# A new stage order for all five engines in both halves of a two-layer graph network

## The diff under test

Only the strings change. In the first block the bias splits `P3`, the load and split of the first projection weights (`P5-0`), the conversion `P4` and the temperature work `P1-0`, `P1-1` get other places, SyncE issues its loads in another order, and many compute stages are exchanged with neighbours. In the second block the places of `X`, `Fe`, `De`, `Xs`, `Sa`, `Z` and others differ. No stage is added or removed.

```diff
 FIRST_ORDER = {
-    "tensor": """Hot-12 Hot-1 Hot-1 K1 A3 A4 A6 Hot-7 A7 A8 Hot-6 P0-0 Hot-8 Hot-3 A14 A15 Hot-2 H-0 A3' H-1 Y-0 H-2 Y-1 A18 H-3
-        A4' A19 H-4 A6' Y-2 Y-3 A7' A8' H-5 Y-4 H-6 Y-5 A14' H-7 A15' Y-6 H-8 Y-7 H-0' Y-8 A18' H-1' Y-0' A19' H-2' C3
-        Y-1' H-3' C4 H-4' Y-2' H-5' C6 Y-3' Y-4' H-6' C8 Y-5' H-7' Y-6' H-8' Y-7' C12 Y-8'""",
-    "scalar": """K0 A3 E6 A6 A7 A10 A14 A15 A16 H-0 A3' P3-0 H-1 H-2 M0 A18 H-3 H-4 P3-1 E6' A6' P6-0 A7' P5-0 P5-1 A10' H-5 H-6
-        A14' P3-2 H-7 A15' P2-0 A16' H-8 H-0' A18' P6-1 H-1' H-2' P4-0 C3 M0' H-3' H-4' C6 P5-2 H-5' P5-3 C7 H-6' C8
-        H-7' H-8' P6-2 C12 P6-3""",
-    "gpsimd": """P1-0 P1-1 P1-2 P1-3 K0 A1 W-0 P0-0 A12 A1' P1-4 W-1 W-2 W-3 W-4 W-5 W-6 A12' P1-5 W-7 W-8 P5-0 P5-1 P6-0 P6-1
-        P0-1 C1 P5-2 P4-0 P5-3 Z0 C10 P6-2 P6-3""",
-    "vector": """K0 A0 A1 A2 A4 K1 A5 W-0 W-1 A7 A9 A11 B11 A12 P1-0 P1-1 A13 W-2 A0' A15 A16 A1' A17 A2' L-0 P3-0 R-0 W-3 L-1
-        R-1 L-2 C4 P1-2 A4' W-4 L-3 M2 A5' T-0 T-1 P3-1 W-5 W-6 T-2 L-4 A7' T-3 A9' A11' B11' A12' W-7 L-5 P1-4 A13' W-8
-        L-6 T-4 T-5 L-7 A16' A15' A17' T-6 R-0' L-8 R-1' T-7 L-0' T-8 C0 C1 L-1' P2-0 C2 M2' T-0' L-2' L-3' T-1' C5 L-4'
-        T-2' T-3' L-5' P1-3 C7 T-4' L-6' T-5' C9 L-7' C10 T-6' C11 L-8' C12 T-7' T-8'""",
-    "sync": """K0 K1 W-0 W-1 K2 K3 P6-0 W-2 P1-0 P6-1 P0-0 P5-0 W-3 P5-1 W-4 W-5 W-6 W-7 W-8 P6-2 P7-0 P1-1 P5-2 P5-3 P6-3""",
+    "tensor": """Hot-12 K1 Hot-1 Hot-1 A3 A4 A6 Hot-7 A7 A8 P0-0 Hot-6 Hot-8 Hot-3 A14 A15 Hot-2 H-0 A3' H-1 Y-0 H-2 A4' A18 H-3
+        Y-1 A19 H-4 A6' Y-2 Y-3 A7' A8' H-5 Y-4 A14' H-6 A15' Y-5 H-7 Y-6 H-8 Y-7 H-0' Y-8 A18' H-1' Y-0' H-2' A19' H-3'
+        Y-1' H-4' C3 Y-2' H-5' C4 Y-3' C6 Y-4' C8 H-6' Y-5' H-7' Y-6' H-8' C12 Y-7' Y-8'""",
+    "scalar": """K0 A3 P3-0 E6 A6 A7 A10 A14 P5-0 A15 A16 P3-1 H-0 H-1 A3' H-2 A18 M0 H-3 H-4 A6' E6' P2-0 A7' P6-0 P5-1 A10' H-5
+        A14' P5-2 H-6 A15' H-7 A16' H-8 H-0' P6-1 H-1' A18' H-2' H-3' P5-3 H-4' M0' C3 H-5' C6 C7 P6-2 C8 H-6' H-7' H-8'
+        P3-2 C12 P6-3 P4-0""",
+    "gpsimd": """P1-0 P1-1 P1-2 P1-3 K0 A1 P0-0 P1-4 W-0 W-1 P1-5 A12 A1' W-2 W-3 W-4 P5-0 W-5 W-6 A12' W-7 P6-0 W-8 P6-1 P5-1
+        P5-2 P0-1 C1 P5-3 C10 Z0 P6-2 P6-3 P4-0""",
+    "vector": """K0 A0 A1 A2 K1 A4 A5 P3-0 W-0 W-1 A7 A9 A11 B11 A12 A13 A0' P1-0 A15 A16 A17 A1' P1-1 A2' W-2 L-0 R-0 W-3 L-1
+        A4' R-1 L-2 W-4 A5' L-3 M2 T-0 T-1 P1-2 W-5 L-4 W-6 P1-4 T-2 T-3 A7' A9' A11' B11' A12' P2-0 A13' L-5 W-7 T-4
+        L-6 A16' A15' W-8 L-7 T-5 A17' T-6 R-0' L-8 R-1' L-0' T-7 T-8 C0 L-1' C1 L-2' C2 M2' T-0' L-3' L-4' T-1' T-2' C4
+        C5 L-5' C7 T-3' T-4' C9 C10 L-6' P3-1 C11 P1-3 L-7' T-5' T-6' L-8' C12 T-7' T-8'""",
+    "sync": """K0 K2 K1 W-0 W-1 P5-0 W-2 K3 P1-0 P0-0 W-3 W-4 P5-1 W-5 P6-0 P6-1 W-6 W-7 P5-2 W-8 P6-2 P5-3 P6-3 P7-0 P1-1""",
 }
...
 LAST_ORDER = {
-    "tensor": """Fa-0 Fa-1 Fa-2 Fb-0 C3' C4' Fc-0 Fb-1 Fa-3 Ft-0 C6' Fc-1 Ft-1 C8' Fb-2 Ft-2 Fc-2 Fb-3 C12' Fc-3 Fa-0' DT Fa-1'
-        X-0 Ft-3 Fa-2' Fb-0' X-1 Fb-1' X-2 Ft-0' Fc-0' X-3 X-4 Ft-1' Fa-3' DA Fb-2' Sm-0 Sx-0 Fc-1' Sx-1 Ft-2' Sm-1 Sx-2
-        Sx-3 Sm-2 Fb-3' Z-0 Ft-3' Fc-2' Z-1 Sa-0 Fc-3' Z-2 Sm-3 Sa-1 Sb-0 X-0' Z-3 Sb-1 Sc-0 Sa-2 DT' X-1' Sc-1 Sd-0
-        X-2' Se-0 Sb-2 X-3' Sa-3 Sc-2 X-4' Sd-1 DA' Sg-0 Sd-2 Se-1 Sx-0' Sm-0' Sb-3 Sx-1' Sx-2' Sa-0' Sm-1' Sc-3 Z-0'
-        Sd-3 Se-2 Sg-1 Se-3 Sg-2 Sa-1' Sx-3' Sg-3 Sm-2' Sb-0' Z-1' Sa-2' Sb-1' Sc-0' Z-2' Sc-1' Sd-0' Sm-3' Sa-3' Sb-2'
-        Se-0' Sd-1' Sg-0' Sc-2' Z-3' Sb-3' Se-1' Sd-2' Sc-3' Sg-1' Se-2' Sd-3' Sg-2' Se-3' Sg-3'""",
-    "scalar": """Fa-0 Fe-0 Fe-1 Fa-1 C3' Fa-2 Fc-0 Fe-2 C6' Fa-3 Ft-0 C7' Fe-3 Ft-1 Fc-1 C8' Ft-2 Fc-2 C12' Fc-3 Fa-0' Fe-0' DT
-        Fe-1' Fa-1' X-0 Ft-3 Xs-0 Fa-2' X-1 De X-2 Ft-0' Fe-2' Fc-0' Xs-1 Xs-2 X-3 X-4 Ft-1' Xs-3 DA Xs-4 Fa-3' Fe-3'
-        Sx-0 Sx-1 Ft-2' Sx-2 Sx-3 Fc-1' Ft-3' Fc-2' Z-0 Z-1 Fc-3' Z-2 X-0' Z-3 Sq-0 Sc-0 DT' Xs-0' Sc-1 Sq-1 X-1' Sd-0
-        X-2' Se-0 Xs-1' Sc-2 Xs-2' X-3' De' X-4' Sd-1 Xs-3' DA' Xs-4' Sq-2 Sx-0' Sx-1' Se-1 Sx-2' Sq-3 Sd-2 Sc-3 Sd-3
-        Se-2 Se-3 Z-0' Sx-3' Sq-0' Z-1' Sc-0' Sc-1' Sd-0' Z-2' Sq-1' Se-0' Sc-2' Sd-1' Z-3' Sq-2' Se-1' Sq-3' Sc-3'
-        Sd-2' Se-2' Sd-3' Se-3'""",
-    "gpsimd": """C1' Fe-0 Fe-1 Fe-2 Fe-3 C10' Fe-0' Fe-1' Pd-0 Fe-2' Fe-3' Sb-0 Pd-1 Sb-1 Pd-2 Pd-3 Sq-0 Sb-2 Sb-3 Sq-1 Sq-2 Sq-3
-        Sb-0' Pd-0' Pd-1' Pd-2' Sb-1' Pd-3' Sb-2' Sq-0' Sb-3' Sq-1' Sq-2' Sq-3'""",
-    "vector": """C0' C1' Fa-0 Wz-0 C2' C4' Fa-1 Fe-0 Wz-1 Fe-1 Fb-0 Fa-2 C5' Fc-0 Fb-1 Fa-3 C7' Fe-2 Fe-3 Fb-2 C9' Fc-1 C10' C11'
-        Fc-2 Fb-3 C12' Fc-3 Fa-0' DT Fa-1' D1 Fe-0' Fe-1' X-0 Fb-0' D2 Fb-1' X-1 Fa-2' X-2 Fe-2' Fc-0' D3 X-3 X-4 Fa-3'
-        Fb-2' Sm-0 Fe-3' Sm-1 Sm-2 Fc-1' Fb-3' Fc-2' Sa-0 Fc-3' Sm-3 Sa-1 Sy-0 Sy-1 X-0' DT' Sc-0 Sa-2 Sc-1 D1' X-1'
-        X-2' Sy-2 D2' Sc-2 X-3' D3' X-4' Sg-0 Sa-3 Sm-0' Sy-3 Sm-1' Sc-3 Sa-0' Sg-1 Sg-2 Sg-3 Sa-1' Sy-0' Sm-2' Sy-1'
-        Sc-0' Sa-2' Sc-1' Sm-3' Sa-3' Sy-2' Sg-0' Sc-2' Sy-3' Sc-3' Sg-1' Sg-2' Sg-3'""",
+    "tensor": """Fa-0 Fa-1 Fa-2 C3' Fb-0 Fb-1 C4' Fc-0 Ft-0 C6' Ft-1 Fa-3 Fb-2 C8' Ft-2 Fc-1 Fb-3 Fc-2 Ft-3 C12' Fc-3 Fa-0' DT
+        X-0 Fa-1' X-1 Fa-2' Fb-0' X-2 X-3 Fb-1' Fc-0' X-4 Ft-0' Fa-3' DA Ft-1' Fc-1' Sx-0 Sm-0 Sx-1 Fb-2' Sx-2 Sm-1
+        Ft-2' Z-0 Fb-3' Fc-2' Sm-2 Sx-3 Ft-3' Fc-3' Sm-3 Sa-0 Z-1 Sa-1 Z-2 Sb-0 X-0' Sa-2 Sb-1 Sc-0 DT' Z-3 Sc-1 Sd-0
+        Sa-3 Sb-2 X-1' Se-0 X-2' Sc-2 Sg-0 Sd-1 Sb-3 X-3' X-4' DA' Se-1 Sd-2 Sm-0' Sc-3 Sx-0' Sg-1 Sx-1' Sa-0' Se-2 Sd-3
+        Sg-2 Sa-1' Se-3 Sx-2' Sm-1' Sg-3 Z-0' Sb-0' Sx-3' Sa-2' Sm-2' Z-1' Sb-1' Sc-0' Sm-3' Z-2' Z-3' Sc-1' Sd-0' Sb-2'
+        Se-0' Sa-3' Sc-2' Sg-0' Sd-1' Sb-3' Se-1' Sd-2' Sc-3' Sg-1' Sd-3' Se-2' Se-3' Sg-2' Sg-3'""",
+    "scalar": """Fe-0 Fa-0 Fa-1 Fe-1 Fa-2 C3' Fe-2 Fc-0 Ft-0 C6' Ft-1 C7' Fe-3 C8' Fa-3 Ft-2 Fc-1 Fc-2 C12' Fc-3 Fe-0' DT Ft-3
+        Fa-0' Fa-1' X-0 Fe-1' X-1 Fa-2' De Xs-0 Xs-1 X-2 X-3 Fe-2' Fc-0' Xs-2 X-4 Ft-0' Fa-3' Xs-3 Xs-4 DA Ft-1' Sx-0
+        Sx-1 Fe-3' Sx-2 Ft-2' Fc-1' Fc-2' Sx-3 Ft-3' Z-0 Fc-3' Z-1 Z-2 X-0' Sc-0 Sq-0 Z-3 Xs-0' DT' Sd-0 Sc-1 Sq-1 X-1'
+        Se-0 Sc-2 Sq-2 X-2' De' Xs-1' Xs-2' X-3' Sd-1 X-4' Xs-3' DA' Xs-4' Se-1 Sq-3 Sc-3 Sx-0' Sd-2 Sx-1' Se-2 Sd-3
+        Se-3 Sx-2' Z-0' Sx-3' Z-1' Sq-0' Sc-0' Sc-1' Sd-0' Z-2' Se-0' Sq-1' Sq-2' Sc-2' Sd-1' Z-3' Se-1' Sq-3' Sc-3'
+        Sd-2' Sd-3' Se-2' Se-3'""",
+    "gpsimd": """C1' Fe-0 Fe-1 Fe-2 Fe-3 C10' Fe-0' Pd-0 Pd-1 Fe-1' Fe-2' Fe-3' Sb-0 Sb-1 Sb-2 Pd-2 Sq-0 Pd-3 Pd-0' Sb-3 Sq-1
+        Sq-2 Sb-0' Pd-1' Sq-3 Pd-2' Sb-1' Sq-0' Pd-3' Sb-2' Sb-3' Sq-1' Sq-2' Sq-3'""",
+    "vector": """C0' C1' Fa-0 C2' Wz-0 Fa-1 Fe-0 Wz-1 Fe-1 Fb-0 C4' Fa-2 Fb-1 C5' Fe-2 Fc-0 C7' Fa-3 Fb-2 Fe-3 C9' Fc-1 C10' Fb-3
+        C11' Fc-2 C12' Fc-3 Fa-0' DT D1 Fe-0' Fa-1' X-0 D2 X-1 Fe-1' Fb-0' Fa-2' X-2 Fb-1' Fc-0' D3 X-3 X-4 Fe-2' Fa-3'
+        Sm-0 Fb-2' Sm-1 Fe-3' Fc-1' Fb-3' Fc-2' Sm-2 Sm-3 Sa-0 Fc-3' Sa-1 Sy-0 Sy-1 Sc-0 X-0' DT' Sa-2 D1' Sy-2 Sc-1
+        Sa-3 D2' Sg-0 X-1' Sc-2 X-2' D3' X-3' X-4' Sy-3 Sc-3 Sg-1 Sm-0' Sa-0' Sg-2 Sg-3 Sm-1' Sa-1' Sy-0' Sm-2' Sa-2'
+        Sy-1' Sm-3' Sc-0' Sc-1' Sy-2' Sa-3' Sg-0' Sc-2' Sy-3' Sc-3' Sg-1' Sg-2' Sg-3'""",
     "sync": """Cs DA Cs' DA' Sg-0 Sg-1 Sg-2 Sg-3 Sg-0' Sg-1' Sg-2' Sg-3'""",
 }
```

## The computation

```python
x = x + elu(attention(layernorm(x), adj, W0))            # graph attention, layer 0        (stages A)
x = x + shared_ffn(h) + sum_top2(mask_e * ffn_e(h))      # 8 experts + 1 shared, gelu      (H, L, Y, T)
x = x + gelu(attention(layernorm(x), adj.T, W1))         # graph attention, layer 1        (stages C)
# layer 1 ffn: soft assignment of nodes to 64 slices, a bidirectional state-space scan on the slices, and back
fx, xm = h @ W_fx.T + b, h @ W_x.T + b
sw = softmax((xm @ W_slice.T + b_slice) / temp)          # Fa, Fe
st = (sw.T @ fx) / (sw.sum() + 1e-5)                     # Fb
z, xBC, dt = split(st @ in_w.T)                          # Z, X, DT
x_, B, C = split(silu(causal_conv3(xBC)))                # X, Xs
y = scan_forward(...) + scan_backward(...) + x_ * D      # D1..D3, DA, Sm, Sa, Sb
x = x + (sw @ (rmsnorm(y * silu(z)) @ out_w.T)) @ out_w2.T + out_b    # Sc, Sd, Se, Sg
```

## Where the time went without the edit

| | |
|---|---|
| time before | 326.89 us (325.92 to 327.64) |
| the profiled execution, its own time | 324.1 us |
| its span, slowest core (all cores) | 322.4 us (318.8 to 322.4) |
| TensorE busy | 285.7 us (89%) |
| VectorE busy | 244.1 us (76%) |
| ScalarE busy | 204.0 us (63%) |
| GpSimd busy | 100.6 us (31%) |
| the chain that ended last | PE 31%, DVE 12%, issue 5% of the span |

### Profiler output for the unedited kernel

The page is one execution under the profiler, slowest core; times in us unless marked ns, Lnnn a source line. Parts: engine busy times, 40 slices in busy tenths (PEclk is TensorE's granted clock), DMA queues, the critical chain, the costliest instruction groups (busy, mean ns, idle before and its releaser), DMA issues.

```text
span 322.4 us, 7410 instructions; the slowest of 8 cores (318.8 to 322.4 us)
## 1 busy us (share of the span) xinstructions
PE 285.7 (89%) x2857; PEld 188.7 (59%) x2894; DVE 244.1 (76%) x624; ACT 204.0 (63%) x366; POOL 100.6 (31%) x113
## 2 busy tenths in 40 slices
PE   7778799889989999896576599989999999999996
PEld 3444385866766658674255365485555466666564
DVE  5385887889999684897998789984979984699520
ACT  1400999999999999995357385894246564322331
POOL 5340722427604004314213123132071214533210
PEclk9976999999999999999999999999999999999999
DMA  4993162030141000000000000000000000000000
GB/s 106 207 243 87 59 212 66 11 124 2 35 127 57 2 3 2 1 2 0 2 0 3 0 2 19 0 8 2 1 2 18 0 5 14 16 11 2 8 12 16
DMA packets 8618, 12.00 MB, mean 37 GB/s; under 512 B 3771, under 2 KB 5317, under 8 KB 8582
## 3 DMA queue, kind: packets, MB, share of 16 engines
q1 hardware_dynamic: 8582, 11.51, 13.1%
HBM read 10.62 MB, written 0.52 MB: 35 GB/s over the span
## 4 chain that ended last, share of the span: by engine, by line
PE 31%; DVE 12%; issue 5%; POOL 2%; ACT 1%; SPq 1%; DMA 1%; ACTq 0%; POOLq 0%; DVEq 0%
PE bank L1062 6%; PE bank L1063 6%; PE bank L1061 5%; PE bank L1242 2%; PE bank L1285 2%; PE bank L1299 2%; POOL swbd L1425 1%; PE bank L1222 1%; PE bank L1259 1%; PE bank L1191 1%; DVE cv L1555 1%; DVE U L1492 1%; DVE rowmax_d L1458 1%; SPq L1648 1%; PE bank L1126 1%
## 5 line engine op out<-in xcount | busy, mean ns | idle before, releaser
L743 DVE TENSOR_TENSOR g_lo<-bank,g_hi 128x512 bf16<-128x512 f32 x72 | 46.5, 682 | 9.4 <-ACT bank L643 9.0
L642 ACT ACTIVATE g_hi<-bank,b 128x512 bf16<-128x512 f32 x72 | 51.2, 711 | 1.7 <-PE bank L526 1.2
L539 PE MATMUL bank<-w_hi,g_hi 128*128 128x128 bf16 x288 | 49.1, 219 | 0.7 <-DVE g_lo L743 0.5
L643 ACT ACTIVATE bank<-bank,b 128x512 f32<-128x512 f32 x72 | 49.6, 689 | 0.0
L541 PE MATMUL bank<-w_hi,g_lo 128*128 128x128 bf16 x288 | 49.1, 219 | 0.0
L540 PE MATMUL bank<-w_lo,g_hi 128*128 128x128 bf16 x288 | 49.1, 219 | 0.0
L539 PEld LDWEIGHTS bank<-w_hi,g_hi 128*128 128x128 bf16 x288 | 28.2, 98 | 2.3 <-DVE g_lo L743 0.8
L525 PE MATMUL bank<-h2lo,w_hi 128*128 128x512 bf16 x71 | 26.9, 379 | 2.9 <-DVE g_lo L743 2.2
L540 PEld LDWEIGHTS bank<-w_lo,g_hi 128*128 128x128 bf16 x288 | 28.2, 98 | 1.2
L541 PEld LDWEIGHTS bank<-w_hi,g_lo 128*128 128x128 bf16 x288 | 28.2, 98 | 0.0
L425 POOL TENSOR_TENSOR w_lo<-w_stage,w_hi 128x1024 bf16<-128x1024 f32 x9 | 19.5, 2173 | 25.6 <-DVE w_hi L876 25.4
(11 more groups left out here) (295 smaller groups left out, 702.8 us busy)
## 6 DMA issues: line engine op xcount, KB each, us to landing
w_stage<-in_experts SPq DMA_DIRECT2D x9, 512.0 KB, 4.3
inw_stage<-in_in_wT SPq DMA_DIRECT2D x4, 584.0 KB, 6.5
wo_stage<-in_hy_outT SPq DMA_DIRECT2D x4, 256.0 KB, 5.2
X<-in_x SPq DMA_DIRECT2D x2, 256.0 KB, 5.2
out_x<-X SPq DMA_DIRECT2D x8, 64.0 KB, 1.6
adj_a<-in_adj SPq DMA_DIRECT2D x1, 256.0 KB, 4.0
W_x<-in_W_x SPq DMA_DIRECT2D x1, 256.0 KB
adj_c<-in_adj SPq DMA_DIRECT2D x1, 256.0 KB, 7.5
```

What stands on the lines that cost most here:

```text
L539: pe.matmul(out, m.g_hi[e % 3][:, k, tok(t)], m.w_hi[:, e, d], start=(k == 0), stop=False)
L642: act.activation(m.g_hi[e % 3][:, k, :], psH[k][:], ACT.Gelu, bias=bias)
L643: act.activation(psH[k][:], psH[k][:], ACT.Gelu, bias=bias).then_inc(c.gelu, 1)
L743: dve.tensor_tensor(m.g_lo[e % 3][:, k, :], psH[k][:], m.g_hi[e % 3][:, k, :], ALU.subtract).then_inc(p.lo, 1)
```

## Expected

ScalarE's gelu passes were taken to bound 34 to 145 us, waits mostly over VectorE 150 to about 215, then TensorE. Terms -1.0 - 1.0 + 2.0 - 1.5 = -1.5 us gave 325.4 us, range 320.5 to 330.0.

## On the chip

The kernel now needs 2.7% more time.

The changed kernel takes 332.97 us (332.44 to 333.29, 6 runs) against 325.96 us (321.92 to 327.64, 6 runs). The ratio is 1.027 with a 95% interval of 1.021 to 1.033: 7 us slower, outside the forecast range of 320.5 to 330.0. In some executions the cores of a whole die run slower at a lower clock; these are left out of every ratio, and as the two dies of the profiled execution here (332.44 us, a span of 330.7 us on its slowest core) differ by 3.3 us, no cause is taken from it alone.

What follows compares the result with a forecast made beforehand.

Steps and rivals of the forecast that it cites:

- second block: After the seam: ScalarE needs 10 table loads instead of 12, freeing 2.6 us, mostly off the path; -1.5 us.
- head: Before the experts: VectorE's 1.73 us wait ahead of group 0's second normalisation goes, less crowding by loads and GpSimd; -1.0 us.
- seam: Last gelu to second block, 5.3 us before: nine copies wait for the last bias split, about 7.3 us; +2.0 us.
- expert stretch: ScalarE's gelu passes: it sheds 1.3 us of work, of which nearly full TensorE lets through about 1.0; -1.0 us.
- The way to the other side: Whole kernel: seam at full price, head and second block give nothing, new waits; +2.5 us, 329.4 us; slower 0.28.
- all three parts with a minus sign: Forecast gains: before the experts -1.0 us, in the gelu passes -1.0 us, after the first block -1.5 us.

## Afterwards

### Why the prediction was wrong

The forecast was 1.5 us faster; the kernel is 7 us slower. Two groups of places in the order explain it. First, the last bias split stands behind the last gelu, and nine small copies that the end of the first block waits for stand behind it: with both late bias splits put back, the changed kernel took 328.9 us instead of 333.0, and the gap between last gelu and second block fell from 7.50 to 5.26 us. Second, the new head, the first 35 us with their loads: with the old head as well it took 325.65 us, level with the kernel before (ratio 1.002, 0.998 to 1.005). That leaves nothing measurable in the time for the rest, though not in the mean of all cores, which is still 1.7 us longer (322.1 us for 320.4).

- **The seam was forecast at +2.0 us; its own length was right, its worth was not.** The forecast gave nine copies 6.8 us and the whole 7.3 us (with the split of 0.29 its terms add up to 7.1); 7.50 was measured. But taking it away won 4.1 us. With the seam short, the new second block ran 1.0 us shorter. With the same late split the kernel before lost 1.4 us (0.6 to 2.5), or 2.1 us in the mean of all cores, where the changed kernel lost 3.6: the seam and little else in the one, the seam and 1.0 us of second block in the other. The lower clock does not explain the 1.0: in the kernel before with the late split all eight cores fell to it between 147 and 157 us, and seven kept a second block of 171.5 to 171.8 us. Which wait of the new second block lengthens behind a long seam stays open, as does the rest of the 4.1.
- **The head was forecast at -1.0 us, and this is the step that failed first.** The prediction took a 1.73 us wait of VectorE, ahead of the second normalisation, out of one row and allowed 0.7 us for crowding, without laying out the new neighbours. The wait did go, but what stands ahead of it came later: the first attention's last matmul ended at a mean of 19.2 us for 16.6, and the normalisation at 27.3 for 25.6. GpSimd's clears and weight centring came to stand beside VectorE's first normalisation and scaling, which went from 1.12 to 2.41 us and, on half of the cores, from 0.76 to 2.44. The Trainium skill, in "SBUF — State Buffer", section "Who interferes with whom", says that GpSimd and VectorE share a port pair, which, when VectorE runs in a mode that uses two ports, one of them holds for a whole instruction. The trace agrees in the times, though it does not show the ports: with GpSimd's clears and weight centring moved away both groups were back at 1.12 and 0.76 us. But that edit alone made the first gelu 3.9 us later, since the centring, which TensorE's next stage needs, then stood behind expert weights that the new load order brings late. So the head's loss is shown as one piece, and how it divides is not. The mean first gelu went from 31.66 to 32.96 us where 30.7 was forecast.
- **The expert stretch was forecast at -1.0 us on the count of ScalarE's work.** The count was right in kind where TensorE kept its clock: 110.9 us on the two cores without a fall, against 111.6 before, so 0.7 us of the 1.0 was won. On the other six the clock fell once or twice and the stretch took 112.4 to 114.1 us, a mean of +0.9. The prediction priced ScalarE's work and left out the clock of an engine nearly as full. The Trainium skill describes under "TensorE: Matmul & The Clock Gate", section "HAM oscillation — how this bites in real kernels", that idle gaps throw TensorE back to half its clock. The gaps in this stretch do not bear it out by themselves: a wait of 1.9 us for the second group's second normalisation stands on all eight cores, with and without a fall; moving that stage later brought one of 2.6 us, and six cores still fell; with the old head the wait was 2.2 us, and six of eight cores kept the clock. What makes the falls stays open, beyond that they go with the new head. How much of the head's 3.3 us is the earlier gelu and how much the clock was not separated.
- **The second block was forecast at -1.5 us for two table loads fewer.** The count was right: ScalarE's instructions went from 366 to 364. The forecast gain did not come. The block became longer, 173.4 us for 171.8; behind a short seam 172.3. Putting its old order back gave 0.9 and 1.3 us in two pairs, each within its interval; in the traces the old order took 171.5 to 171.9 us on seven of eight cores before the change, on seven with the late split alone put into that kernel, on six with all but the expert stretch old, and on three with only the second block old, where the other five had a late clock fall. Which of its moves costs this was not tried. The Trainium skill, "ScalarE: Activation LUTs", section "What ACT_TABLE_LOAD costs", counts about 1,380 ns of drain on top of a load's 1,283 ns. The traces show 1.28 us for a load with work starting within 0.02 us on either side; the measurement decides.
- **The way to the other side was named with 329.4 us**, with the seam at its full price, 1.0 us still won in the expert stretch and 1.5 us for new waits. Its sign and its seam were right; it was too mild, because the seam was worth twice its length and all three parts with a minus sign turned into losses, and the range ended at 330.0.

### What to carry to other kernels

Before moving small work "behind" a long stage, follow who waits for it, up to the end of the block: here a 0.28 us cast held nine copies and, through them, all five engines. When an order is changed, price not only the waits it removes but the new neighbours: which VectorE and GpSimd instructions now run side by side, which load comes behind which, and whether filler work now stands ahead of work on the chain. An order is one piece. Half of an old one in a new one gave the worst results here (ratios of 1.038 to 1.058, the highest with a wait of 17.3 us). And look at all cores: the time is that of the slowest, which can be level while the mean core still loses 1.7 us.

### What the runs showed of the hardware

- GpSimd clears (two of 0.96 us) beside a VectorE normalisation made it 2.41 us for 1.12; a GpSimd subtraction (1.87 us) beside four small scalings made them 2.44 for 0.76.
- A fall of TensorE's clock in the expert stretch costs about 1.5 us: 110.9, 112.4 to 112.6 and 114.0 us for none, one and two falls. The same kernel shows all three on different cores of one execution.
- Six copies of 0.2 KB keep SyncE's queue for 3.66 us, 0.6 each. At the end of a block this is time of all engines.
- Idle time ahead of a block is not worth the same everywhere: in the mean of all cores 2.2 us of it cost 2.1 us in one kernel and 3.6 in the other.
- What a fall of the clock costs depends on the place: in the kernel before with the late split, falls at 147 to 157 us left the second block at 171.5 to 171.8 us on seven cores, and the one core with a further fall, at 184 to 191 us, took 173.0.
